# Two layers over 16 batch entries: interleaved per entry, or one layer after the other through DRAM

## The edit

The order of units becomes all 16 entries through layer 0, then all 16 through layer 1. The first layer's output is stored to a DRAM tensor `x_mid`, and the second layer loads it from there, two steps ahead as x itself. Both `xin` and both `xr` now alternate by step, and the residual of a unit, its output and its store share one `xr`; `late_x` is gone. The second layer's weights stay out of the start: ScalarE issues their loads in steps 2 to 15, and their bias products, shifts, bounds, scales and splits are hooks inside steps 4 to 16, most of them one per step; all their low halves move from VectorE (keys, queries) to GpSimd, with ScalarE doing the scaling for it. Ahead of step 0 and within it, the first layer's preparation is reordered, x of entry 1 is normalized earlier, and ScalarE takes two of its bounds. Inside all steps some orders change: on VectorE the sums of a query tile are interleaved with the maximum and the shift of the next, on the move queue the moves of hT come ahead and the film rows and the load of x come elsewhere, on ScalarE and GpSimd the turns of h, q and k change. Steps 0 to 17 are now written out, 18 to 29 are a loop.

```diff
+        x_mid = nc.dram_tensor("x_mid", (B, T, D), F32, kind="Internal").ap()
+        x_from, x_to = (x_rows, mid_rows), (mid_rows, out_rows)
+        def unit(u):
+            return (u // B, u % B)
...
+            def load_x(w, side, L, b):
+                n0 = count(sp, 4 * w - 4)
+                n1 = count(sp, 16 * (b + 1))
+                sp.wait_ge(act_xn, n0)
+                sp.wait_ge(pool_xr, n0)
+                if L == 1:
+                    for t in range(NT):
+                        sp.wait_ge(s_store[t], n1)
+                sp.dma_start(xin[side][:, :, :], x_from[L][b]).then_inc(s_x, 16)
...
-                if side is not None:
-                    x_move(u + 1, 0, side)
...
-                query_move(u, 0)
-                key_move(u, 0)
-                h_move(v, 0)
-                load_film_rows(u, *rows)
-                query_move(u, 1)
-                h_move(v, 1)
-                if x:
-                    load_x(*x)
-                h_move(v, 2)
-                key_move(u, 1)
-                h_move(v, 3)
+                if N2:
+                    load_x(u + 2, side, *N2)
+                if N:
+                    x_move(u + 1, 0, 1 - side)
+                    x_move(u + 1, 1, 1 - side)
+                    load_mask(u + 1, *N)
+                    x_move(u + 1, 2, 1 - side)
+                    x_move(u + 1, 3, 1 - side)
+                if Bu:
+                    h_move(v, 0)
+                query_move(u, 0)
+                key_move(u, 0)
+                if Bu:
+                    h_move(v, 1)
+                query_move(u, 1)
+                if Bu:
+                    h_move(v, 2)
+                    h_move(v, 3)
+                key_move(u, 1)
                 query_move(u, 2)
                 key_move(u, 2)
                 query_move(u, 3)
                 key_move(u, 3)
...
+                load_film_rows(u, *A)
+                if Bu:
+                    store(v, 1 - side, *Bu)
...
+            def residual(u, side, t):
+                if reused(u, 2):
+                    n = count(pool, 16 * (u - 1))
+                    pool.wait_ge(s_store[t], n)
+                tt(xr[side][:, t, :], xin[side][:, t, :], bo[:, :], ALU.add).then_inc(pool_xr, 1)
...
-                dst = xin[1] if L == 0 else xr[1]
-                stt(dst[:, t, :], ps[:, YBANK[t], :], c1(L, CO), xr[L][:, t, :], ALU.mult, ALU.add).then_inc(dve_o, 1)
+                stt(xr[1 - side][:, t, :], ps[:, YBANK[t], :], c1(Bu[0], CO), xr[1 - side][:, t, :], ALU.mult, ALU.add).then_inc(dve_o, 1)
...
+                def query_after(t):
+                    query_total(t - 1)
+                    query_max(t)
+                    query_part(t - 1)
+                    query_shift(t)
+                    query_factor(t - 1)
...
+            extras = {0: {"start": lambda: weight_shift(0, WQ), "key0": query_scale, "key1": query_constant, "keys": value_shift,
+                          "query0": lambda: weight_bound(0, WV), "query2": value_scale, "query3": value_low, "queries": output_scale,
+                          "end": film_end},
+                      5: {"start": lambda: film_read(1, 0)}, 6: {"start": second_film, "key1": lambda: film_scale(1)},
+                      8: {"start": second_norm}, 9: {"start": lambda: weight_shift(1, WK)}, 10: {"start": lambda: weight_shift(1, WQ)},
+                      11: {"start": lambda: weight_shift(1, WV)}, 12: {"start": lambda: weight_bound(1, WK), "key1": scale_key},
+                      13: {"start": lambda: weight_bound(1, WQ), "key1": scale_query},
+                      14: {"start": lambda: weight_bound(1, WV), "key1": scale_value},
+                      16: {"key1": lambda: weight_bound(1, WO), "late": scale_output}}
...
-            step(0, 0, (0, 0), None, None, {"key1": lambda: column_max(0, WQ), "keys": half_film, "query0": lambda: column_max(0, WV),
-                                            "queries": rest_of_film})
-            column_max(0, WO)
-            film(1, (0, 1))
-            column_max(0, FILM)
-            film(1, (2, 3))
-            bias(1, WK)
-            bias(1, WQ)
-
-            def value_columns():
-                column_max(1, FILM)
-                bias(1, WV)
-
-            def value_max():
-                column_max(1, WV)
-
-            def output_max():
-                column_max(1, WO)
-
-            step(1, 1, (0, 1), (0, 0), None, {"key0": value_columns, "key1": lambda: column_max(1, WK), "query0": lambda: column_max(1, WQ),
-                                              "queries": value_max, "value1": output_max}, early=True)
-            with pe.Fori(1, B - 1) as i:
-                step(2 * i, 0, (1, i - 1), (0, i), (0, i + 1))
-                step(2 * i + 1, 1, (0, i + 1), (1, i - 1), (1, i))
-            step(30, 0, (1, 14), (0, 15), None, early=True)
-            step(31, 1, (1, 15), (1, 14), None)
-            step(32, 0, None, (1, 15), None)
+                film(0, 1)
+                column_max(0, WO)
+
+            def plain_step(u, extra={}):
+                step(u, u % 2, unit(u) if u < 2 * B else None, unit(u - 1) if u else None, unit(u + 1) if u < 2 * B - 1 else None, extra)
+
+            extras = {0: {"key2": lambda: column_max(0, WQ), "keys": lambda: film(0, 0), "query2": lambda: column_max(0, WV),
+                          "queries": rest_of_film, "end": lambda: column_max(0, FILM)},
+                      4: {"query0": lambda: film(1, 0)}, 5: {"query0": lambda: film(1, 1)}, 6: {"key1": lambda: column_max(1, FILM)},
+                      8: {"query0": lambda: bias(1, WK)}, 9: {"query0": lambda: bias(1, WQ)}, 10: {"query0": lambda: bias(1, WV)},
+                      12: {"key1": lambda: column_max(1, WK)}, 13: {"key1": lambda: column_max(1, WQ)},
+                      14: {"key1": lambda: column_max(1, WV)}, 16: {"query0": lambda: column_max(1, WO)}}
+            for u in range(18):
+                plain_step(u, extras.get(u, {}))
+            with pe.Fori(9, 15) as i:
+                step(2 * i, 0, (1, 2 * i - 16), (1, 2 * i - 17), (1, 2 * i - 15))
+                step(2 * i + 1, 1, (1, 2 * i - 15), (1, 2 * i - 16), (1, 2 * i - 14))
+            for u in range(30, 33):
+                plain_step(u)
```

More of the change, by code:

```diff
@@ L112, in build, with raw @@
[L112 to L117, removed]
+        def raw(m, L=1):
+            return wsp[L][:, m].rearrange("p a k n -> p (a k n)").bitcast(F32).rearrange("p (k n) -> p k n", k=NC)
@@ L272, in load_x @@
[L272 to L291, removed]
@@ new lines, in store, with load_film @@
+            def store(v, side, L, b):
+                for t in range(NT):
+                    n = count(sp, 4 * v + t + 1)
+                    sp.wait_ge(s_rows, 16 * 4)
+                    sp.wait_ge(dve_o, n)
+                    sp.dma_start(x_to[L][b][:, t, :], xr[side][:, t, :]).then_inc(s_store[t], 16)
+            def load_film(q):
+                if q == 3:
+                    sp.wait_ge(pe_film, 1)
+                sp.dma_start(quarter(0, q), w[0][4].rearrange("(k p) n -> p k n", p=P)[:, :, 256 * q:256 * q + 256]).then_inc(s_film[0][q], 16)
@@ L422, in _ @@
+            with sp.Fori(9, 15) as i:
+                moves(2 * i, 0, (1, 2 * i - 16), (1, 2 * i - 17), (1, 2 * i - 15), (1, 2 * i - 14))
+                moves(2 * i + 1, 1, (1, 2 * i - 15), (1, 2 * i - 16), (1, 2 * i - 14), (1, 2 * i - 13))
+            plain_step(30)
+            plain_step(31)
             for t in range(NT):
                 h_move(31, t)
-            store(15, 31)
+            store(31, 1, 1, 15)
             for t in range(NT):
-                sp.wait_ge(s_store[t], 16 * (B + 1))
+                sp.wait_ge(s_store[t], 16 * 2 * B)
@@ L546, in step @@
                 if A:
-                    if A[0] == 0:
-                        pool.wait_ge(s_x, 16 * (A[1] + 1))
-                    if Bu is None:
+                    pool.wait_ge(s_x, 16 * (u + 1))
+                    if A[0] == 1:
+                        pool.wait_ge(s_bo, 16 * 2)
+                    elif Bu is None:
                         pool.wait_ge(s_bo, 16)
-                    if reused(u, 2) and not late:
-                        pool.wait_ge(dve_o, 4 * v)
-                    if not late:
-                        for t in range(NT):
-                            residual(u, *A, t)
+                    elif not reused(u, 2):
+                        pool.wait_ge(pe_film, 3)
+                    for t in range(NT):
+                        residual(u, side, t)
                 if N:
@@ L580, in step @@
                     query_lo(1)
-                if "middle" in extra:
-                    extra["middle"]()
                 if Bu:
-                    h_lo(1)
                     h_lo(2)
+                    h_lo(3)
                 if A:
                     query_norm(2)
-                if Bu:
-                    h_lo(3)
-                if A:
                     query_lo(2)
@@ L595, in step @@
```

(148 more changed lines are left out.)

684 lines of the change are left out of this document (255 added, 429 removed).

## The computation

```python
def layer(x, emb, mask, g, b, Wq, bq, Wk, bk, Wv, bv, We, be, fs, fb, Wo, bo):
    xn = layernorm(x, g, b)
    q, k, v = xn @ Wq + bq, xn @ Wk + bk, xn @ Wv + bv      # each 512 x 512 per batch entry
    q = softmax(q per head, over the head's width)          # masked rows: k = -inf (or -1e6), v = 0
    k = softmax(k, over the 512 rows)
    att = einsum('bhse,bhsd->bhed', k, v)                    # per head; 16 heads, then 8
    y = q @ att
    scale, shift = split(silu(emb) @ We + be)                # the film rows, one pair per batch entry
    h = layernorm(y, fs, fb) * (1 + scale) + shift
    return x + silu(h) @ Wo + bo
out = layer1(layer0(x))     # the first layer has 16 heads, the second 8
```

## The kernel as it stood

| | before |
|---|---|
| time, median of 3 runs | 1812.07 us (1809.96 to 1815.91) |
| profiled execution: its time, its span | 1812.86 us, 1810.4 us |
| TensorE busy | 1611.9 us (89%) |
| VectorE busy | 1417.7 us (78%) |
| GpSimd busy | 1033.0 us (57%) |
| ScalarE busy | 795.8 us (44%) |
| DMA, mean share of 16 engines | 2 to 8 tenths, mostly 5 to 6 tenths |
| moved | 211.24 MB, of it 59.66 MB read from and 16.91 MB written to HBM |

### Its profile

The page is one execution under the profiler, slowest core; times in us unless marked ns, Lnnn a source line. Parts: engine busy times, 40 slices in busy tenths (PEclk is TensorE's granted clock), DMA queues, the critical chain, the costliest instruction groups (busy, mean ns, idle before and its releaser), DMA issues.

```text
span 1810.4 us, 29850 instructions
## 1 busy us (share of the span) xinstructions
PE 1611.9 (89%) x9441; PEld 801.7 (44%) x9441; DVE 1417.7 (78%) x2565; ACT 795.8 (44%) x1346; POOL 1033.0 (57%) x1112
## 2 busy tenths in 40 slices
PE   3867549999999999999999999999999999999795
PEld 1323214444444444444444444444444444444353
DVE  2766648878788888888888888888888888887774
ACT  1330425544444445555444444445554545444441
POOL 3050285656566666666666666665666666665533
PEclk9888769999999999999999999999999999999997
DMA  8252335555656565555555565656555465645533
GB/s 250 70 126 84 76 66 109 108 119 104 141 108 140 104 156 110 125 118 107 129 100 139 106 146 102 151 110 145 111 114 124 96 139 101 151 100 121 111 64 88
DMA packets 580875, 211.24 MB, mean 117 GB/s; under 512 B 543494, under 2 KB 551702, under 8 KB 580844
## 3 DMA queue, kind: packets, MB, share of 16 engines
q1 hardware_dynamic: 574572, 202.47, 51.5%
q10 hardware_dynamic: 6272, 8.39, 1.4%
HBM read 59.66 MB, written 16.91 MB: 42 GB/s over the span
## 4 chain that ended last, share of the span: by engine, by line
PE 32%; DVE 28%; issue 14%; POOL 10%; DMA 8%; SPq 3%; ACT 3%; ACTq 1%; DVEq 0%; POOLq 0%
PE ps L1448 21%; PE ps L1493 5%; DMA hT<-hhl 4%; DVE yh L1080 4%; DVE nqmax L1097 3%; DMA Ks<-khl 3%; POOL qf L432 3%; DVE rq L1110 3%; PE ps L1508 3%; POOL hhl L432 2%; DVE Vs L1121 2%; POOL qhl L432 2%; DVE ybs L1061 2%; DVE rq L1108 2%; DVE yh L1117 1%
## 5 line engine op out<-in xcount | busy, mean ns | idle before, releaser
L1448 PE MATMUL ps<-wsp,xT 128*128 128x512 f16 x3072 | 683.1, 382 | 6.1 <-DVE Vs L1121 6.1
L1448 PEld LDWEIGHTS ps<-wsp,xT 128*128 128x128 f16 x3072 | 297.3, 98 | 363.1 <-DVE Vs L1121 21.5
L1448 PE MATMUL ps<-wsp,hT 128*128 128x512 f16 x1536 | 350.5, 385 | 53.7 <-DMA hT<-hhl 53.3
L1448 PE MATMUL ps<-xT,wsp 128*128 128x512 f16 x1536 | 362.0, 387 | 33.8 <-DMA xT<-yh 29.7
L696 ACT ACTIVATE kf<-kf,nkmax 128x512 f32<-128x512 f32 x128 | 92.4, 722 | 424.7 <-DVE nkmax L1056 424.7
L1448 PEld LDWEIGHTS ps<-wsp,hT 128*128 128x128 f16 x1536 | 148.1, 99 | 250.6 <-DMA hT<-hhl 71.1
L432 POOL TENSOR_TENSOR hhl<-yh,hhl 128x512 f16<-128x512 f32 x128 | 149.0, 1164 | 189.1 <-ACT hhl L719 189.1
L1448 PEld LDWEIGHTS ps<-xT,wsp 128*128 128x128 f16 x1536 | 148.5, 99 | 200.9 <-issue 48.1
L432 POOL TENSOR_TENSOR xr<-xin,bo 128x512 f32<-128x512 f32 x128 | 158.4, 1270 | 93.0 <-DMA out<-xr 60.4
L432 POOL TENSOR_TENSOR qhl<-qf,qhl 128x512 f16<-128x512 f32 x128 | 148.6, 1161 | 80.4 <-ACT qhl L743 80.4
L743 ACT ACTIVATE qhl<-qf 128x512 f16<-128x512 f32 x128 | 80.6, 629 | 252.4 <-POOL qf L432 252.4
(11 more groups left out here) (149 smaller groups left out, 2121.3 us busy)
## 6 DMA issues: line engine op xcount, KB each, us to landing
xin<-in_x SPq DMA_DIRECT2D x16, 1024.0 KB, 5.8
gb<-film_rows SPq DMA_DIRECT2D x32, 512.0 KB, 3.9
out<-xr SPq DMA_DIRECT2D x64, 256.0 KB, 2.2
madd<-in_mask_BxS_ik SPq DMA_DIRECT2D x16, 256.0 KB, 3.3
madd<-in_mask_BxSx_fk SPq DMA_DIRECT2D x16, 256.0 KB, 3.3
Ks<-khl SPq DMA_TRANSPOSE x128, 3.3
qT<-qhl SPq DMA_TRANSPOSE x128, 3.3
hT<-hhl SPq DMA_TRANSPOSE x128, 3.2
```

What stands on the lines that cost most here:

```text
L1448: last = mm(ps[:, into, :], stationary(a, k), moving(b, k), start=(n == 0), stop=(n == 11))
```

## A guess before measuring

TensorE sets the pace mid-kernel. First mark 127, 31 steps 1534.5 and 35.5 after the last mark make 1697 us; plus 32 for preparation, less 10 for hT waits, plus 2 between span and time: 1721 us, range 1685 to 1768.

## Measured

New time over old: 0.9468, so faster.

The changed kernel takes 1717.26 us, median of 4 runs (1716.97 to 1718.42), against 1813.99 us of the kernel before on the same chip: a ratio of 0.9468, with a 95% interval of 0.9444 to 0.9492. The profiled execution spans 1715.3 us, 95.1 us less than the 1810.4 us of before.

A forecast was written before the change was run, and what follows sets the result against it.

The forecast's parts named there:

- the 78 us of irregular time at both ends: First and last steps: 78 us beyond 31 steps at the 49.5 us pitch, expected to go entirely.
- First mark at 127 us in place of 162.5: Start of the first step's attention read: 127 us instead of 162.5, as second-layer film and bias products leave the stretch ahead.
- 32 us for the preparation inside the steps: Steps 2 to 16: 32 us added for TensorE products near 18 us and VectorE work of 45 us, partly hidden.
- 10 us from the shorter waits for the transposed hT: Waits for transposed hT, 38.1 us in 27 times: 10 us less, as its moves go ahead on the queue.
- The extra store and load run beside the work: One more store and load of x per batch, claimed to run beside the work; no time added in the sum.
- The way to a slower kernel: Waits for store and 1 MB load, 4 us on each of 31 steps: about 1845 us; chance of slower 0.03.

## Review

### Why the prediction was right

The forecast was 1721 us, in a range of 1685 to 1768 us, and the kernel took 1717.26 us against 1813.99 us (ratio 0.9468). The main cause is the one it named: with all rows through one layer before the next, and the second layer's weights made inside regular steps, the irregular stretches at both ends are gone. By the starts of the step's attention read-out on VectorE, one per step, the way to the first fell from 162.5 to 120.6 us, the first interval from 115.6 to 47.8 us, and the one between steps 30 and 31 from 61.5 to 48.8 us: 122.4 us in all. The regular steps between paid 30.5 us back (1386.4 to 1416.9 us), and the last two stretches gave another 3.2 us. With only the orders inside the steps put back to those of before, the changed kernel still spanned 1746.2 us against 1810.4 us, so 64.2 of the 95.1 us come from the order of the rows, the place of the preparation and the new start; the orders inside the steps made the other 30.9 us.

A walk from one kernel to the next splits the 95.1 us of span. It goes by one traced execution of each kernel, so a few us here or there are not settled by it:

- **Moving the preparation, 28.9 us net.** Left out of the kernel before, it freed 78.2 us at the start (27.8 us ahead of the first mark, 50.4 us in the first interval). Left out of the changed kernel it freed 49.3 us of span (1715.3 to 1666.0 us). The same work is cheaper inside regular steps but far from free. The 78.2 us are those of the start alone: the kernel before without the preparation spanned only 60.5 us less, since its regular loop ran 17.7 us longer. By the medians of the runs it saved 71.1 us (1816.12 to 1745.0 us), so the net gain of moving it lies between 11 and 29 us, as one takes the whole span or the start.
- **No wait of an entry's second layer for its first, 30.2 us.** With the preparation gone from both and nearly the same orders inside the steps, the two irregular intervals lost 16.9 and 13.3 us. Of these, 8.0 and 9.4 us were waits of TensorE for the moved x, and its granted clock there rose from 0.92 to 1.00. The first of the two may hold some of the new start as well, which was not varied alone.
- **The new start, 13.3 us**: the first mark in the same pair of kernels, 134.7 against 121.4 us.
- **The orders inside the steps, 20.5 us** without the preparation (1686.5 to 1666.0 us). With it they are worth 30.9 us (1746.2 to 1715.3 us), since they also make the preparation cheaper: it costs 59.7 us with the old orders and 49.3 us with the new.
- What is left of the sum, about 2 us, is the regular stretch (2.7 us between the kernel before and the changed one without preparation and with the old orders) less some tenths at the end.

Point by point:

**That the 78 us of irregular time at both ends go, since no step needs the output of the one before it: right.** Taken against the steady 49.5 us, both intervals went to or below it. The forecast did not say how much of them was the preparation; most of it was, since the interval at the start fell from 115.6 to 65.2 us with the preparation gone, where the one at the end stayed (62.3 us). In the kernel before, TensorE's wait of 20.9 us for the moved x in step 2 looks like the wait for the first layer's output, but GpSimd stood in front of it with weight halves: in its trace it splits the value and output weights from 236.2 to 252.8 us and takes up the statistics of x only then, though VectorE had finished the first tile's at 240.6 us. With the preparation gone this wait was 8.0 us.

**First mark at 127 us in place of 162.5: right way, 6 us short** (120.6 us), for two errors of opposite sign. The forecast laid all of its 35.5 us on the preparation, which gave 27.8 us; the reordered start gave 13.3 us and had no term.

**32 us for the preparation inside the steps: mis-sized, 49.3 us measured.** The TensorE part was put at 18 us, with 15 bias matmuls of 0.6 us. But the rows list every float32 matmul as two records: a bias product is 8 records and 3.65 us, with 1.12 us for the bias row, so three products are about 14 us, and the film product is 64 records and 2 x 7.08 us. TensorE was busy 34.7 us less without the preparation (1587.9 against 1553.2 us); some 31 us of it are the preparation's own records, with 2 us of column maxima, and the rest is that the other matmuls ran a little longer. The Trainium skill, in FP8 and Floating Point Precision, section TensorE Precision Notes, says that true FP32 takes four passes through the array. The trace agrees: 12 float16 matmuls of 512 columns take 2.75 us, 0.23 us each, and 4 float32 ones of 512 columns take 3.65 us, 0.91 us each. The other 14.6 of the 49.3 us are time in which TensorE stands still. VectorE was 28.7 us busier with the preparation (1376.2 against 1347.5 us), where the estimate was 45.

**10 us from the shorter waits for the transposed hT, whose moves go ahead: mis-sized, and the reason only half of it.** The waits did not shrink by 10 us but went: over the regular steps (335 to 1660 us of each trace) TensorE waited for hT 38.1 us before and not at all after. But it waits 32.5 us there where it did not wait before: for VectorE to read the value products out of PSUM into `Vs`, which frees the bank of a later projection. So as waits go, most of what was won at hT came back elsewhere. The orders inside the steps gave 20.5 us without the preparation and 30.9 us with it. Putting back the move queue's order alone, which the reason was about, took the kernel to 1832.28 us, slower than before the change; putting back the engines' orders alone gave 1785.05 us; putting back both gave 1750.23 us. The moves go out one after another in program order, each behind a wait for the halves it moves, so their order has to be the order in which the engines make them. The gain belongs to the pair, not to one of them.

**The extra store and load run beside the work: right as far as it was tested.** GpSimd's waits for a store ahead of the residual grew from 60.4 us in 14 steps to 166.1 us in 29 (83.7 for `x_mid`, 82.4 for the output), and the stores took 5.0 us (`x_mid`) and 4.5 us (the output) to land instead of 2.2. Nevertheless the steady pitch fell from 49.5 to 48.5 us. The way to a slower kernel, 4 us more in every step, didn't come about. With the old orders inside the steps and no preparation, 28 steps that each store and load 1 MB took 1383.7 us, where the kernel before, with one store and one load in two steps, took 1386.4 us. No kernel left the way through DRAM out of the new order of rows, so a small cost that grouping the layers made good is not excluded.

That the total came out within 4 us is luck: errors cancel. In terms of the sum, 1697 us were forecast without the preparation and with the old orders, and 1686.5 us measured (6 of the 10.5 us are the first mark); the orders took off 20.5 us in place of 10, and the preparation put on 49.3 us in place of 32.

### What to carry to other kernels

When a loop is even and tight and its ends are not, mark one instruction per step and price every interval against the steady one: that sum (78 us here) was found from a few starts. Work moved into full steps keeps a price of its own, here 49.3 us against the 78.2 us that it had cost at the start; count it in records and durations of the same product in the trace, not in instructions of the source. The order in which a queue issues moves and the order in which the engines make the data belong together: change both or neither, since with either put back alone this kernel took 35 or 82 us more than with both put back.

### What the runs showed of the hardware

In the long idle stretch before the change TensorE's granted clock was lower too, so the matmuls that ran there took longer: it was 0.70 from 225 to 280 us, with TensorE busy 26.25 of 55 us, and 1.00, the upper of its two levels, in the next 55 us, with TensorE busy 53.39 us. Over the whole kernel the same number of matmul records, 9441, kept TensorE busy 1611.9 us before at a mean granted clock of 0.964 and 1587.9 us after at 0.984.

With the preparation left out of the kernel before, the regular loop, whose instructions are the same in number, was slower in the one trace: 1404.1 in place of 1386.4 us, with the mean granted clock of TensorE at 0.98 in place of 1.00 and TensorE busy 1340.98 in place of 1325.63 us for the same 8053 records. How much of that belongs to the kernel was not settled. Its five executions spanned 1740.0 us at a mean clock of 0.973 to 1749.9 us, the traced one, at 0.967; those of the kernel before beside it spanned 1807.6 us at 0.967 to 1819.8 us at 0.959. That both layers read the first layer's weights does not do it alone: the changed kernel without the preparation reads them too, and its 28 intervals ran at 1.00.

In this kernel a move queue and engines whose orders disagree cost more than either order does: 51.7 and 50.2 us a step where the matched old orders take 49.3 and the matched new ones 48.5.
